# A four-block vision kernel on Trainium2: part of a depthwise convolution moved to TensorE, the last output by image, other orders

## The edit

- The last two units (6 and 7) take their first four taps as products on TensorE: the padded tile is the moving operand, and the weights are diagonal matrices, made once on ScalarE by scaling the identity. The sum lies in PSUM. The other five taps are done on VectorE for each image by itself, the first of them reading PSUM, and gelu and gate follow by image.
- The output of the last unit is made, added and stored by image; pair 4 is stored last.
- The products of layer norm and of the squares use 96 partitions and 96 moving columns instead of 128 of each, so the tiles vh and v0sq aren't cleared any more by GpSimd. The projections read 96 partitions.
- The orders of all engines, and with them the tables BANK and FREE, are new. Among them: some of the products of zeros come elsewhere, the taps are single steps in VectorE's list, and the load of the states of quad 1 is issued ahead of a store of quad 2.

```diff
-LNSQ = 7 * 17 + 128
+LNSQ = 7 * 17 + C
...
-        v0sq = [sb(f"v0sq{i}", [128, N]) for i in range(2)]
+        v0sq = [sb(f"v0sq{i}", [C, N]) for i in range(2)]
...
-        lnw = sb("lnw", [128, 128])
+        lnw = sb("lnw", [C, C])
...
+        diags = sb("diags", [128, 6 - FS, PT, 128])
...
+        def gated(j, i):
+
+            return j + 1 if j < FS else FS + 2 * (j - FS) + i + 1
...
             def from_sequences(q):
                 sp.wait_ge(s["hs_done"], q + 1)
                 after(sp, "rows_placed", q - 1)
-                sp.wait_ge(s["ssq_done"], 2 * q + 2)
                 sp.dma_start(hsr[q % 2][C:C + S, :].rearrange("s (b n) -> s b n", b=8), hs[q % 2][:, 0, :]
                              ).then_inc(s[f"hs_in{q}"], 16)
                 for j in range(4):
@@ -328,6 +335,10 @@
             def store(p, event, count):
                 sp.wait_ge(s[event], count)
                 sp.dma_start(out[:, p * N:(p + 1) * N], pix(xs, p)).then_inc(s["stored"], 16)
+
+            def store_image(p, i, event, count):
+                sp.wait_ge(s[event], count)
+                sp.dma_start(out[:, image(p, i)], xs[:, image(p, i)]).then_inc(s["stored"], 16)
...
             to_sequences(0)
             to_sequences(1)
             from_sequences(0)
+            from_sequences(1)
             to_sequences(2)
-            from_sequences(1)
             to_sequences(3)
             from_sequences(2)
             from_sequences(3)
@@ -352,9 +363,10 @@
             store(3, "finish_done", 3)
             store(5, "finish_done", 4)
             store(6, "finish_done", 5)
+            store_image(7, 0, "finish_done", 6)
+            store_image(7, 1, "finish_done", 7)
             store(4, "gap_finish_done", 2)
-            store(7, "finish_done", 6)
-            sp.wait_ge(s["stored"], 16 * PAIRS)
+            sp.wait_ge(s["stored"], 16 * (PAIRS + 1))
...
-                    pe.wait_ge(s["vh_zero"], q + 1)
                     freed(pe, "proj", q)
-                last = mm(own("proj", q)[:, :], w("proj")[:, 128 * a:128 * a + 128], pix(vh[q], a),
+                last = mm(own("proj", q)[:, :], w("proj", 0, C)[:, 128 * a:128 * a + 128], pix(vh[q], a)[0:C, :],
                           start=a == 0, stop=a == 1)
                 if a == 1:
                     last.then_inc(s["proj_done"], 1)
@@ -424,21 +435,17 @@
                 if p == 0:
                     pe.wait_ge(s["lnw_done"], 1)
                 if a == 0:
-                    pe.wait_ge(s["vh_zero"], q + 1)
                     freed(pe, "ln", q)
                 for c in range(2 * NP):
-                    mm(own("ln", q)[:, (4 * a + c) * 17:(4 * a + c) * 17 + 128],
-                       vh[q][:, a * N + c * HALF:a * N + (c + 1) * HALF], lnw[:, :], start=True, stop=True)
+                    mm(own("ln", q)[:, (4 * a + c) * 17:(4 * a + c) * 17 + C],
+                       vh[q][0:C, a * N + c * HALF:a * N + (c + 1) * HALF], lnw[:, :], start=True, stop=True)
 
             def mean_squares(p):
                 q, a = p // 2, p % 2
-                ones = cols["ones"][0]
                 pe.wait_ge(s["v0sq_done"], p + 1)
-                if p == 0:
-                    pe.wait_ge(s["sq_zero"], 1)
                 for c in range(2 * NP):
-                    last = mm(own("ln", q)[:, LNSQ + 4 * a + c:LNSQ + 4 * a + c + 128],
-                              v0sq[p % 2][:, c * HALF:(c + 1) * HALF], wt[:, ones:ones + 128], start=True, stop=True)
+                    last = mm(own("ln", q)[:, LNSQ + 4 * a + c:LNSQ + 4 * a + c + C],
+                              v0sq[p % 2][:, c * HALF:(c + 1) * HALF], w("ones", 0, C), start=True, stop=True)
                 last.then_inc(s["ssq_done"], 1)
...
+            def tap_product(p):
+
+                j, u = 3 * (p // 4) + p % 4 - 1, p % 4 - 1
+                pe.wait_ge(s["tpad_done"], j + 1)
+                pe.wait_ge(s["diags_done"], j - FS + 1)
+                freed(pe, "tap", j - FS)
+                for t in range(PT):
+                    src = tpad[j % 2][:, t // 3:t // 3 + NP * HP, t % 3:t % 3 + W].rearrange("p (i h) w -> p i h w", i=NP)
+                    last = mm(img(own("tap", j - FS)[:, :]), diags[:, j - FS, t, :], src[:, :, 0:H, :], start=t == 0, stop=t == PT - 1)
+                last.then_inc(s["tap_products"], 1)
+
             def output_product(p):
                 g, u = p // 4, p % 4 - 1
-                pe.wait_ge(s["prod_done"], 3 * g + u + 1)
+                pe.wait_ge(s["prod_done"], gated(3 * g + u, 1))
                 freed(pe, "out", 3 * g + u)
                 mm(own("out", 3 * g + u)[0:C, :], w("wmain"), prod[u][:, :], start=True, stop=True).then_inc(s["out_done"], 1)
 
+            def last_output(i):
+                at = slice(i * PIX, (i + 1) * PIX)
+                pe.wait_ge(s["prod_done"], gated(5, i))
+                freed(pe, "out", 5 + i)
+                mm(own("out", 5 + i)[0:C, 0:PIX], w("wmain"), prod[2][:, at], start=True, stop=True).then_inc(s["out_done"], 1)
...
-            project(0)
+            warm_up(4, 2)
             first_means(1)
             more_powers(8)
+            project(0)
             project(1)
-            filter_table()
             layer_norm_products(0)
+            layer_norm_products(1)
...
+            convolve(7, 1)
+            to_spectrum(4)
             mix_channels(5)
-            transpose_convolved(6)
-            to_spectrum(4)
-            to_spectrum(5)
-            convolve(7, 0)
-            means(2, 6)
-            from_spectrum(5)
-            convolve(7, 1)
-            output_product(1)
-            output_product(2)
             transpose_convolved(7)
             mix_channels(6)
+            to_spectrum(5)
+            output_product(2)
+            from_spectrum(5)
+            means(2, 7)
+            to_spectrum(6)
+            warm_up(6, 2)
+            from_spectrum(6)
             output_product(3)
-            to_spectrum(6)
+            mix_channels(7)
+            tap_product(6)
+            to_spectrum(7)
             gap_product(0, 0)
-            from_spectrum(6)
-            means(2, 7)
             gap_product(0, 1)
+            from_spectrum(7)
             gap_product(0, 2)
-            warm_up(6, 2)
-            mix_channels(7)
+            tap_product(7)
+            gap_product(1, 0)
+            gap_product(1, 1)
             output_product(5)
-            to_spectrum(7)
-            gap_product(1, 0)
-            from_spectrum(7)
-            gap_product(1, 1)
             output_product(6)
+            last_output(0)
+            last_output(1)
             gap_product(1, 2)
...
+            def make_diagonals(j):
+                u = j % 3
+                act.wait_ge(s["w_in3"], 16)
+                act.wait_ge(s["w_in1"], 16)
+                for t in range(PT):
+                    last = f(diags[:, j - FS, t, :], w("ident"), ACT.Copy, scale=w("wdw")[:, 9 * u + t:9 * u + t + 1])
+                last.then_inc(s["diags_done"], 1)
...
+            def gelu_image(p, i):
+                j, u = p - 2, p % 4 - 1
+                act.wait_ge(s[("tap_first", "tap_second")[i]], (9 - PT) * (j - FS + 1))
+                act.wait_ge(s["prod_done"], gated(j - 1, i))
+                f(ge[MID:128, i * PIX:(i + 1) * PIX], conv[j % 2][0:MID, i * HP:i * HP + H, :].rearrange("p h w -> p (h w)"),
+                  ACT.Gelu).then_inc(s["ge_done"], 1)
...
-            def zero_states(q):
-
-                nc.gpsimd.memset(vh[q][:, :], 0.0).then_inc(s["vh_zero"], 1)
-
-            def zero_squares():
-                for i in range(2):
-                    last = nc.gpsimd.memset(v0sq[i][:, :], 0.0)
-                last.then_inc(s["sq_zero"], 1)
...
+            def tap(p, t):
                 j, u = 3 * (p // 4) + p % 4 - 1, p % 4 - 1
-                if third == 0:
+                if t == 0:
                     dve.wait_ge(s["tpad_done"], j + 1)
                     after(dve, "ge_done", j - 1)
                     after(dve, "prod_done", j - 1)
-                weights = w("wdw")[:, 9 * u:9 * u + 9]
+                    if j == 0:
+                        dve.wait_ge(s["w_in3"], 16)
+                weights = w("wdw")[:, 9 * u + t:9 * u + t + 1]
                 acc = conv[j % 2][:, :, :]
-                for t in range(3 * third, 3 * third + 3):
-                    src = tpad[j % 2][:, t // 3:t // 3 + ROWS, t % 3:t % 3 + W]
-                    if t == 0:
-                        last = ts(acc, src, weights[:, 0:1], None, ALU.mult)
-                    else:
-                        dve.wait_ge(s["tap_steps"], 9 * j + t)
-                        last = stt(acc, src, weights[:, t:t + 1], acc, ALU.mult, ALU.add)
-                    last.then_inc(s["tap_steps"], 1)
+                src = tpad[j % 2][:, t // 3:t // 3 + ROWS, t % 3:t % 3 + W]
+                if t == 0:
+                    last = ts(acc, src, weights, None, ALU.mult)
+                else:
```

(302 more changed lines are left out.)

447 lines of the change are left out of this document (201 added, 246 removed), and 19 rows, old and new, of tables (BANK, FREE).

## The computation

```python
x = x + L0(_gn(x), ...)   # 16-state scans along rows and columns, layer norm, a gate of 96 -> 16 -> 96
x = x + L1(_gn(x), ...)   # differences to pixels two away, maximum, 192 -> 96 product, gelu
x = x + L2(_gn(x), ...)   # depthwise convolution 11x11, kernel from 4 bumps
x = x + L3(_gn(x), ...)

def L3(x, fft_filter, w_in, w_dw, w_out):            # P = 8, hid = 96
    t = jnp.einsum('bchw,oc->bohw', x, w_in)
    tf = jnp.fft.rfft2(t.reshape(b, hid, hb, P, wb, P), axes=(3, 5))
    tf = tf * fft_filter[None, :, None, :, None, :]
    t = jnp.fft.irfft2(tf, s=(P, P), axes=(3, 5)).reshape(b, hid, h, w)
    t = jax.lax.conv_general_dilated(t, w_dw, (1, 1), 'SAME', feature_group_count=hid)   # 3x3
    x1, x2 = (t[:, :hid // 2], t[:, hid // 2:])
    g = jax.nn.gelu(x1, approximate=False) * x2
    return jnp.einsum('bchw,oc->bohw', g, w_out)
```

## Where the time went without the edit

| | before |
|---|---|
| median of 3 runs | 177.91 us (177.83 to 178.35) |
| the profiled execution | 177.87 us, span 176.0 us |
| busy: TensorE, VectorE, ScalarE, GpSimd | 92%, 83%, 60%, 38% |
| chain that ended last | TensorE 67%, VectorE 21%, DMA 4%, SyncE's queue 3%, issue 3% |
| TensorE waits for the gate of VectorE (L575 after L1215) | 7.5 us in 2 waits, the longest 4.1 us |

### Its profile

The page is one execution under the profiler, slowest core; times in us unless marked ns, Lnnn a source line. Parts: engine busy times, 40 slices in busy tenths (PEclk is TensorE's granted clock), DMA queues, the critical chain, the costliest instruction groups (busy, mean ns, idle before and its releaser), DMA issues.

```text
span 176.0 us, 3022 instructions
## 1 busy us (share of the span) xinstructions
PE 161.4 (92%) x908; PEld 120.1 (68%) x908; DVE 146.5 (83%) x385; ACT 105.0 (60%) x301; POOL 67.8 (38%) x124
## 2 busy tenths in 40 slices
PE   6997998999999999999999999999999999972652
PEld 3442967795887747977977698999998975430120
DVE  0799989783989899798995929999979999999962
ACT  3081678769978899779979865364574444421010
POOL 8785497945265661545555240033120100300000
PEclk9999999999999999999999999999999999996557
DMA  5990171312021100000000000000000001010143
GB/s 131 302 256 4 23 116 16 52 24 47 4 34 26 26 9 0 2 0 4 0 0 0 2 4 0 2 0 4 0 0 0 4 0 45 12 33 0 45 136 89
DMA packets 7695, 6.38 MB, mean 36 GB/s; under 512 B 4992, under 2 KB 6016, under 8 KB 7680
## 3 DMA queue, kind: packets, MB, share of 16 engines
q1 hardware_dynamic: 7680, 6.20, 15.3%
HBM read 3.05 MB, written 1.57 MB: 26 GB/s over the span
## 4 chain that ended last, share of the span: by engine, by line
PE 67%; DVE 21%; DMA 4%; SPq 3%; issue 3%; ACT 0%
PE bank L525 23%; DVE conv L1480 9%; PE bank L477 4%; PE bank L457 4%; PE bank L488 4%; PE bank L502 4%; PE bank L503 4%; PE bank L546 3%; DMA xs<-x_channels 3%; PE bank L440 3%; PE bank L553 2%; PE bank L561 2%; DVE xs L1497 2%; PE bank L430 2%; PE bank L416 2%
## 5 line engine op out<-in xcount | busy, mean ns | idle before, releaser
L1140 POOL TENSOR_TENSOR rstd<-var,weights 96x2 f32<-96x2 f32 x24 | 21.5, 895 | 62.5 <-DVE var L1409 62.5
L525 PE MATMUL bank<-xw,bumps 128*128 128x192 f32 x256 | 44.6, 329 | 0.0
L525 PEld LDWEIGHTS bank<-xw,bumps 128*128 128x128 f32 x256 | 41.4, 190 | 0.5
L1480 DVE SCALAR_TENSOR_TENSOR conv<-tpad,weights,conv 128x528 f32<-128x528 f32 x48 | 36.8, 767 | 1.4
L840 ACT ACTIVATE squared<-xs 96x256 f32<-96x256 f32 x48 | 19.4, 405 | 6.6 <-DVE xs L1403 6.1
L370 PE MATMUL bank<-blank 128*128 128x512 f32 x28 | 16.1, 705 | 1.3 <-POOL blank L1083 1.3
L1443 DVE TENSOR_TENSOR xw<-bank,weights 128x768 f32<-128x768 f32 x16 | 14.5, 949 | 2.3 <-PE bank L512 2.3
L575 PE MATMUL bank<-prod,weights 128*96 128x512 f32 x12 | 8.1, 774 | 7.5 <-DVE prod L1215 7.5
L1129 POOL TENSOR_SCALAR xs<-xs,rstd0p,shift 96x256 f32<-96x256 f32 x16 | 11.8, 747 | 6.2 <-ACT vh L779 6.2
L370 PEld LDWEIGHTS bank<-blank 128*128 128x128 f32 x28 | 5.8, 224 | 7.0 <-issue 5.3
L876 ACT ACTIVATE v<-xs,shift,rstd 96x256 f32<-96x256 f32 x16 | 8.7, 592 | 2.9 <-POOL shift L1142 2.8
(11 more groups left out here) (154 smaller groups left out, 362.9 us busy)
## 6 DMA issues: line engine op xcount, KB each, us to landing
xs<-x_channels SPq DMA_DIRECT2D x4, 384.0 KB, 7.7
out_channels<-xs SPq DMA_DIRECT2D x8, 192.0 KB, 2.1
lines<-strip SPq DMA_DIRECT2D x4, 128.0 KB, 4.1
seq<-gu SPq DMA_DIRECT2D x16, 32.0 KB, 2.1
weights<-weights_packed SPq DMA_DIRECT2D x1, 493.5 KB, 9.8
weights<-weights_packed SPq DMA_DIRECT2D x1, 350.5 KB, 5.4
weights<-weights_packed SPq DMA_DIRECT2D x1, 336.5 KB, 7.4
weights<-weights_packed SPq DMA_DIRECT2D x1, 258.5 KB, 6.6
```

Source lines behind the costliest of these rows:

```text
L525: last = mm(own("conv", p)[:, co * NP * C:(co + 1) * NP * C], bumps[:, n, r:r + P8, :].rearrange("p a b -> p (a b)"), xw[p % 2][:, n, ci, ...
L1140: tt(rstd[:, b, p, :], var[:, b, p, :], w("mhalf", 0, C)[:, 0:2], ALU.pow).then_inc(s[f"rstd{b + 1}_done"], 1)
L1480: last = stt(acc, src, weights[:, t:t + 1], acc, ALU.mult, ALU.add)
```

## Measured

New time over old: 0.9731, so faster.

The kernel after takes 173.43 us in its profiled execution against 177.87 us; over the compared executions the ratio is 0.9731, with a 95% interval of 0.9684 to 0.9778, so it is 2.7% faster. The undisturbed executions took 172.86 to 173.86 us (one more, at a lower TensorE clock, took 182.73 us and is not compared). The span went from 176.0 to 171.6 us.

A forecast was written before the change was run, and what follows sets the result against it. TensorE was taken to set the pace from about 29 to 142 us, VectorE the end from 143 us. Terms -0.3 - 7.0 + 2.5 - 1.6 = -6.4 us gave 171.5 us, range 167.5 to 175.5.

The forecast's parts named there:

- The stretch in which TensorE has no gap hardly changes, -0.3 us: From about 29 to 142 us TensorE sets the pace; the change hardly shortens it, about 0.3 us in all.
- the smaller products: Layer norm and squares, 128 to 96 moving columns: eight cost 0.86 us against 0.89 us, about 0.3 us in all.
- 18 whole taps of 0.78 us become 20 image taps of 0.34 us, -7.0 us: VectorE, last two units: taps fall from 14.0 to 6.8 us, gates by image cost 0.2 us more; net -7.0 us.
- The order and the wait for the last unit give back 2.5 us: Taps of units 3 and 5 behind the last pair's add, last unit waiting for inverse transform and products: +2.5 us.
- -1.6 us behind the last gate: TensorE after the last gate: 3.74 us becomes 1.3 us at full clock, 2.9 us at half; taken as -1.6 us.
- It is slower if TensorE falls to half clock before both tap products: Last two units: +8.4 us, and the new order costs the full stretch another 2 us: about 182 us; slower 0.05.

## Review

### Why the direction was right and the sum only nearly so

**The main cause.** The kernel is 2.7% faster by two parts, neither of which gains more than 0.4% alone (the new orders alone lose 2%): four of nine taps of the last two units moved from VectorE to TensorE, and new orders of all engines. With all nine taps of the last two units back on VectorE and all else new, the kernel took 181.5 us, a ratio to the kernel before of 1.020. The tap products in the old orders took 181.7 us as first placed (ratio 1.020), 179.1 us with the diagonals made early (1.006) and 177.2 us with the first product moved ahead as well (0.996). Together they took 173.4 us (0.973), against 177.8 to 178.1 us before. The orders bring the last pair forward: its add at the end of the third block comes 4.89 us earlier (its second half starts at 141.39 us instead of 146.28). But they leave nine more whole taps of VectorE, of units 3 and 5, behind that add, and without the tap products the stretch from there to the last gate is 8.74 us longer than before; the tap products take 6.19 us out of that stretch. In turn those taps of unit 5 are what VectorE does while the last two units pass through TensorE and ScalarE: eight of them run from 147.03 to 153.43 us, the first unit's tap products from 149.49 to 152.96 us. The ledger between the add and the last gate, all from the traces:

| kernel | add of last pair (second half) to last gate | behind the last gate | span |
|---|---|---|---|
| before | 22.78 us | 6.94 us | 176.0 us |
| new orders, taps on VectorE | 31.52 us | 5.90 us | 179.7 us |
| old orders, products, diagonals early | 24.00 us | 6.95 us | 177.3 us |
| the same, first product earlier | 22.30 us | 5.74 us | 174.4 us |
| after | 25.33 us | 4.88 us | 171.6 us |

**Direction and range.** The forecast was 171.5 us, in a range of 167.5 to 175.5 us; it came to 173.43 us. Of the forecast -6.4 us, 4.4 us were there.

**The stretch in which TensorE has no gap hardly changes, -0.3 us.** This step failed. The time to the add of the last pair became 4.89 us shorter, and with the taps back on VectorE the new orders still had 4.0 us of it (5.1 us in the same kernel with products of zeros in place of the tap products). A full engine was taken for one whose work must all be done before the point that counts. The 4.89 us have two parts. On TensorE the last convolution ended at 138.96 us instead of 142.28 us: one channel product (0.87 us), two spectra (0.65 us each) and one inverse (about 0.9 us) now stand behind it and one output product (0.86 us) ahead of it, which makes about 2.2 us; where the other 1.1 us come from was not found. From that convolution to its transpose it takes about as long as before (1.51 and 1.72 us). On VectorE the add now starts 0.13 us after the transpose, where before it stood behind three taps of unit 5 and started 1.50 us after it. These are the steps in the timeline of the kernel before (two output products L569, transpose L537, taps L1480, add L1403):

```profile
142.28 1.88 PE L569 MATMUL bank<-prod,weights 128*96 128x512 f32 x4
...
143.64 2.38 DVE L1480 SCALAR_TENSOR_TENSOR conv<-tpad,weights,conv 128x528 f32<-128x528 f32 x3
144.00 0.60 PE L537 MATMUL bank<-weights,y_pix 128*96 128x128 f32 x4
...
145.94 0.41 DVE L1403 SCALAR_TENSOR_TENSOR xs<-bank,xs 96x256 f32<-96x256 f32 x1
```

In the kernel after, first the chain of waits (convolution L532, spectrum L560, channel product L553, transpose L544), then the add in the timeline:

```profile
136.33 2.63 PE bank L532 x16
138.96 0.65 PE bank L560 x2
139.60 0.87 PE bank L553 x8
140.47 0.44 PE bank L544 x4
```

```profile
141.04 0.41 DVE L1432 SCALAR_TENSOR_TENSOR xs<-bank,xs 96x256 f32<-96x256 f32 x1
```

The part of that step on the smaller products was right: 96 moving columns instead of 128 bought nothing that can be seen. Here are sixteen of the squares' matmuls, now 96 by 96, in the timeline of the kernel after:

```profile
50.86 1.98 PE L447 MATMUL bank<-weights,v0sq 96*128 96x96 f32 x16
52.67 0.26 PE L501 MATMUL bank<-sums,weights 96*96 96x4 f32 x2
```

1.81 us for sixteen is 0.113 us each; before, eight with 128 columns took 0.89 us in the chain, 0.111 us each. The stationary operand still has 128 columns. That GpSimd no longer clears the tiles was not tried by itself; GpSimd's busy time fell from 67.8 to 61.0 us. The traces have about as many matmuls up to 60 us after (328) as before (338), in another order, and no gain from it can be read there.

**18 whole taps of 0.78 us become 20 image taps of 0.34 us, -7.0 us.** The mechanism was right, the size a little off: with the taps alone put back, the stretch from the add to the last gate grew by 6.19 us. The mis-sized term is the image tap. One starts about 0.40 us after the other, not 0.34 us. The rows that the figure was taken from are the two halves of an add, on 96 partitions: each lasts 0.41 us, and they start 0.34 us apart. An image tap, on 128 partitions, lasts 0.47 to 0.48 us. The overlap with the next is about the same (0.07 and 0.08 us), so interleaving the images did hide the wait; it is the operation that is longer, and why is not shown. A whole tap, in turn, came every 0.80 us.

**The order and the wait for the last unit give back 2.5 us.** This is the step by which the sum missed. The new orders put 8.74 us into the stretch from the add to the last gate, and made up for a large part of it by the 4.89 us ahead of the add, which the forecast had given up. Taken together at the last gate, the forecast had +2.2 us for both (-0.3 + 2.5); with the taps back on VectorE it came 4.74 us later than before (173.80 against 169.06 us), with the products of zeros besides 3.64 us. Forecast for the last gate was -4.8 us in sum (-0.3 - 7.0 + 2.5), measured -2.34 us (169.06 to 166.72 us). That the time fell into the range is in part luck: two terms were off by 4.6 and 6.2 us, in opposite directions.

**-1.6 us behind the last gate.** Measured -2.06 us. Half clock did it in part: with the tap products in the old orders and the output by pair, what follows the last gate took 6.95 us where the clock was at half and 5.74 us where it was still full as it began. Making the output by image instead of by pair took another 0.45 us off in the new orders, by the trace. At full clock the forecast had 1.3 us for the products behind the gate; they took 1.70 us (166.72 to 168.42 us), as part of the first image's product was still to come at that point.

**It is slower if TensorE falls to half clock before both tap products.** It did not happen: the granted clock was 1.00 throughout. Both tap products ran at 0.43 us an instruction. The Trainium skill (TensorE: Matmul & The Clock Gate, Part 1: The HAM clock gate) calls the throttled state the default that activity releases, with two levels, 1.2 and 2.4 GHz. The traces agree in the end stretch: with the taps back on VectorE, TensorE was busy for 0.14 us in the 5 us from 160 us, and the clock was 0.57 there and 0.50, its lower level, in the next 5 us.

**What stays open.** How much each single move of the new orders gives was not measured, nor which of them the tap products need; the old orders were tried with three placings only. Nor was the clearing of the tiles tried by itself. The worth of the output by image rests on one trace, in which the clock fell far from the edit and made the total useless.

### What to carry to other kernels

Work taken from an engine that sets the end is worth something only if that engine has other work while the replacement runs. Here a relief of 5.0 us of busy time (22.13 to 17.16 us between the add of the last pair and the last gate) shrank to 0.5 us at the last gate in the old order, because waits grew by 4.5 us; so after moving work between engines, look at the new waits ahead of the moved step, and move the independent work of earlier tiles behind the last tile's entry. And read a full engine's list for what stands ahead of the last tile's chain and could stand behind it. A small preparation step (2.4 us of ScalarE for the diagonals) belongs where its engine has slack; in mid pipeline it cost 3.3 us.

### What the runs showed of the hardware that I had not expected

The clock can fall in mid kernel after a short wait. In the kernel with the last output by pair, TensorE had worked without a gap from 40 to 45.05 us (granted clock 1.00), waited 0.90 us for a transfer (`seq`, to 45.95 us) and then ran at half clock from about 46.8 to 53.6 us. At half speed 6.8 us lose 3.4 us, which with the longer wait accounts for the 3.7 us by which the last pair's add came late. In the kernel after, the same wait was 0.63 us, and the clock stayed full. The two lines are from the kernel with the output by pair:

```profile
45.95 2.93 PE L463 MATMUL bank<-seq,toep 128*128 128x64 f32 x16 [0.90 <-DMA seq<-gu]
...
48.96 2.00 PE L494 MATMUL bank<-vh,weights 128*96 128x512 f32 x2
```

It happened in a second kernel. With the diagonals made at 131 us, in the old orders, TensorE waited 1.3 us for ScalarE (133.6 to 135.0 us), and its clock was 0.52 from 136 to 137 us and 0.50 in the next two, after more than 70 us without a gap. But the length of the wait alone doesn't decide: in the old orders with the diagonals made early TensorE waits 0.94 us for the same kind of transfer ahead of 28.90 us, and its clock stays full. What does decide is not shown by these traces.

At the end of the kernel with products of zeros in place of the tap products, these products did not carry the clock over the 3.3 us of idle time that followed.
